# Four changes at once in a 12-layer attention and mixture kernel: early context rows, later waits for stores, another order in the unmasked attention, and every fourth batch loaded already transposed

### Which function is being tuned?

```
x = x + L0_xattn(norm(x), ctx)   # 16 heads; ends in x = LN(x + gelu(x @ ffW1) @ ffW2)
x = x + L0_attn(norm(x))
x = x + L0_ffn(norm(x))          # 8 experts, softmax gate, best two kept
x = x + L1_xattn(norm(x), ctx)   # q = x Wq; k, v = ctx Wkv; 16 heads of 16
                                 # softmax(q k^T/4 + (i - j) * w_rel[h]) v, then @ w_proj
x = x + L1_attn(norm(x))
x = x + L1_ffn(norm(x))          # attention, then 8 experts, best two kept
x = x + L2_xattn(norm(x), ctx)   # one head: Sim = x.w1 + ctx.w2 + (x*w3) ctx^T; softmax(Sim) ctx
x = x + L2_attn(norm(x))
x = x + L2_ffn(norm(x))          # two butterfly products and a gelu
x = x + L3_xattn(norm(x), ctx)   # one head: softmax(q k^T/16 + beta * fside) v
x = x + L3_attn(norm(x))
x = x + L3_ffn(norm(x))          # 16 routed experts and a shared one, silu gate
```

### What was edited?

1. *Early rows.* The context rows of the first two groups of `cross_single` are put among the loads of the layer norm ahead of it (`begin_rows`).
2. *Every fourth batch by load.* In `cross_single` batch 3 of each group is no longer transposed on TensorE and copied by DVE: a DMA brings it from `ctx_t`, the transposed context. Its scores are two matmuls per half (256 columns read with a stride of two, and one column). The rows are still loaded as before.
3. *New order in the unmasked attention.* TensorE makes scores of the next batch ahead of the turn, and values ahead of keys; DVE does the first half of the bias sum and maximum ahead of its copy of the turned probabilities.
4. *Later waits.* `gates` no longer waits for its store of the gate rows; the expert phase waits ahead of its first load of them. The butterflies' store is waited for in the layer norm behind it.

```
+def begin_rows(core, sb, ctx_rows, groups):
+    begun = [(sb(f"rows_early{g}", P, 4, 2, D), sb(f"last_early{g}", 4, D)) for g in range(groups)]
+    for g, (rows, last) in enumerate(begun):
+        core.pending += [(rows[:, :, :, :], ctx_rows[4 * g:4 * g + 4, 0:2 * P, :].rearrange("b (p c) f -> p b c f", c=2)),
+                         (last[:, :], ctx_rows[4 * g:4 * g + 4, 2 * P, :])]
+    return begun
...
 # l2_xattn (and the same in l3_xattn)
+    begun = begin_rows(core, sb, d["ctx"], 2)
     layer_norm(core, core.x, xn)
...
 # cross_attention, TensorE
             def batch(b, j, ahead):
+                if not masked and ahead >= 1:
+                    scores(b + 1, 1 - j)
                 turn(b, j, ahead)
-                if ahead >= 1:
+                if masked and ahead >= 1:
                     scores(b + 1, 1 - j)
-                if masked and ahead >= 1:
                     values(b + 1, 1 - j)
+                elif ahead == 2:
+                    values(b + 2, j)
                 if ahead == 2:
                     keys(b + 2, j)
-                    if not masked:
-                        values(b + 2, j)
                 results(b, j)
...
 # cross_attention, DVE
             def batch(b, j, ahead):
+                if not masked and ahead >= 1:
+                    tops(b + 1, 1 - j, 0)
                 dve.wait_ge(p_turned, START + b + 1)
...
                 if ahead >= 1:
-                    tops(b + 1, 1 - j)
+                    if masked:
+                        tops(b + 1, 1 - j, 0)
+                    tops(b + 1, 1 - j, 1)
...
 # cross_single, queue of SyncE
+                if g >= 2:
+                    sp.wait_ge(scores_ready, START + g - 1)
+                sp.dma_start(ctx_sb[g % 2][:, 3, :, :], ctx_t[4 * g + 3, :, :].rearrange("(k p) m -> p k m", p=P))\
+                  .then_inc(ready_in[g % 2], 16)
...
 # cross_single, TensorE, scores
                 for k in range(KC):
-                    for b in range(4):
-                        ins = pe.matmul(banks[32 * b:32 * b + 32, j, 0:M], q[:, k, tokens(g, b)],
-                                        ctx_sb[j][:, b, k, :], start=(k == 0), stop=(k == KC - 1))
+                    for b in range(3):
+                        pe.matmul(banks[32 * b:32 * b + 32, j, 0:M], q[:, k, tokens(g, b)], ctx_sb[j][:, b, k, :],
+                                  start=(k == 0), stop=(k == KC - 1))
+                for k in range(KC):
+                    pe.matmul(banks[96:P, j, 0:2 * P].rearrange("p (c n) -> p c n", c=2), q[:, k, tokens(g, 3)],
+                              ctx_sb[j][:, 3, k, 0:2 * P].rearrange("p (n c) -> p c n", c=2), start=(k == 0),
+                              stop=(k == KC - 1))
+                for k in range(KC):
+                    ins = pe.matmul(banks[96:P, j, 2 * P:M], q[:, k, tokens(g, 3)], ctx_sb[j][:, 3, k, 2 * P:M],
+                                    start=(k == 0), stop=(k == KC - 1))
...
 # gates
             sp.wait_ge(taken, START + 1)
-            sp.dma_start(gate_rows[0:E, :], gate_t[:, :]).then_inc(kept, 16)
-            sp.wait_ge(kept, START + 16 * (1 + shared))
+            sp.dma_start(gate_rows[0:E, :], gate_t[:, :]).then_inc(core.gates_kept, 16)
+            if shared:
+                sp.wait_ge(kept, START + 16 * shared)
...
 # experts_sum and experts_glu, ahead of the first gate loads
+            sp.wait_ge(core.gates_kept, 16 * core.gate_stores)
...
 # Butterflies.keep
-        queue.wait_ge(self.kept, 32)
...
 # l0_xattn
-    layer_norm(core, xn, core.x, (g3, b3), add=core.x)
+        layer_norm(core, xn, core.x, (g3, b3), add=core.x, stores=(aside.kept, 32))
```

More of the change, by code:

```diff
@@ L64, in __init__ @@
         self.eps = self.keep("eps", [P, 2])
+        self.gates_kept, self.gate_stores = ctx.enter_context(nc.semaphore("gates_kept")), 0
     def keep(self, name, shape, dt=F32):
@@ L119, in split_products, with layer_norm @@
     return ins
-def layer_norm(core, src, dst, scale_shift=None, add=None, jobs=(), mc=KC, parts=None):
+def layer_norm(core, src, dst, scale_shift=None, add=None, jobs=(), mc=KC, parts=None, stores=None):
     nc = core.nc
@@ L147, in layer_norm, with _ @@
         load_pending(core, block, loaded)
+        if stores is not None:
+            @block.sync
+            def _(sp):
+                sp.wait_ge(*stores)
         def spread_bank(t):
@@ L1392, in keys, with tops @@
                 nc.vector.tensor_copy(k_t[j][:, :, :], banks[:, 4:6, 0:M]).then_inc(k_ready, 1)
-            def tops(b, j):
+            def tops(b, j, h):
                 dve.wait_ge(scores_ready, START + b + 1)
@@ L1399, in tops @@
                     dve.wait_ge(p_turned, START + b - 1)
[L1400 to L1408, removed]
+                two_rows = slice(2 * h, 2 * h + 2)
+                s = banks[:, two_rows, 0:M]
+                if not masked:
+                    nc.vector.tensor_tensor(p[j][:, two_rows, :], s, bias[:, two_rows, :], ALU.add).then_inc(summed, 1)
+                    dve.wait_ge(summed, START + 2 * b + h + 1)
+                    s = p[j][:, two_rows, :]
+                nc.vector.tensor_reduce(neg[j][:, two_rows], s, AX, ALU.max, negate=True).then_inc(topped, 1)
             def own(b, j):
@@ L1445, in _, with cross_single @@
             keys(0, 0)
-            tops(0, 0)
+            tops(0, 0, 0)
+            tops(0, 0, 1)
             keys(1, 1)
             loop(dve, batch)
-def cross_single(core, q, out, ctx_rows, row_w, row_src, row_bias, phi=None, phi_w=None, tops=None, product=None):
+def begin_rows(core, sb, ctx_rows, groups):
[4 more added lines that the diff above has]
+    return begun
+def cross_single(core, q, out, ctx_rows, ctx_t, row_w, row_src, row_bias, phi=None, phi_w=None, tops=None, product=None,
+                 begun=()):
     nc = core.nc
-    CONST, DEEP, ITEMS = BLK - 1, 4, 5
+    CONST, DEEP, ITEMS = BLK - 1, 4, 4
     with ExitStack() as mem:
@@ L1461, in sb @@
             return [mem.enter_context(nc.sbuf_tensor(f"{name}{j}_{core.turn}", list(shape), F32)) for j in range(n)]
-        rows_sb, last_sb = sb("rows", P, 4, 2, D, n=DEEP), sb("last", 4, D, n=DEEP)
+        rows_sb = [r for r, _ in begun] + sb("rows", P, 4, 2, D, n=DEEP - len(begun))
+        last_sb = [r for _, r in begun] + sb("last", 4, D, n=DEEP - len(begun))
         ctx_sb = sb("ctx", P, 4, KC, M)
@@ L1467, in cross_single @@
         top, neg, total, inv, const = (sb(n, P, 1) for n in ("top", "neg", "total", "inv", "const"))
-        (block, rows_in0, rows_in1, rows_in2, rows_in3, phi_in0, phi_in1, ctx_made, ctx_act, ctx_dve, scores_ready,
+        (block, ready_in0, ready_in1, rows_in0, rows_in1, rows_in2, rows_in3, phi_in0, phi_in1, ctx_made, ctx_act, ctx_dve, scores_ready,
          const_ready, summed, topped, negated, exped, inverted, normed, p_turned, pt_ready, result_ready, om_ready,
          out_ready, out_taken) = mem.enter_context(
-            phase(core, "rows_in0", "rows_in1", "rows_in2", "rows_in3", "phi_in0", "phi_in1", "ctx_made", "ctx_act",
+            phase(core, "ready_in0", "ready_in1", "rows_in0", "rows_in1", "rows_in2", "rows_in3", "phi_in0", "phi_in1", "ctx_made", "ctx_act",
                   "ctx_dve", "scores_ready", "const_ready", "summed", "topped", "negated", "exped", "inverted",
@@ L1474, in cross_single @@
         rows_in, phi_in = [rows_in0, rows_in1, rows_in2, rows_in3], [phi_in0, phi_in1]
+        ready_in = [ready_in0, ready_in1]
         banks = core.banks8
@@ L1494, in _ @@
                     sp.wait_ge(result_ready, START + g - DEEP + 1)
[L1495 to L1498, removed]
+                if g >= len(begun):
+                    sp.dma_start(rows_sb[g % DEEP][:, :, :, :], ctx_rows[4 * g:4 * g + 4, 0:2 * P, :]
+                                 .rearrange("b (p c) f -> p b c f", c=2)).then_inc(rows_in[g % DEEP], 16)
+                    sp.dma_start(last_sb[g % DEEP][:, :], ctx_rows[4 * g:4 * g + 4, 2 * P, :])\
+                      .then_inc(rows_in[g % DEEP], 16)
+                if g >= 2:
+                    sp.wait_ge(scores_ready, START + g - 1)
+                sp.dma_start(ctx_sb[g % 2][:, 3, :, :], ctx_t[4 * g + 3, :, :].rearrange("(k p) m -> p k m", p=P))\
+                  .then_inc(ready_in[g % 2], 16)
                 if phi is not None:
@@ L1506, in item @@
             def item(g, n):
-                if n == 0:
-                    pe.wait_ge(rows_in[g % DEEP], START + 32 * (g // DEEP + 1))
-                if n < 2:
+                if n == 0 and g >= len(begun):
+                    pe.wait_ge(rows_in[g % DEEP], START + 32 * (g // DEEP + (g % DEEP >= len(begun))))
+                if n == 1:
                     if g >= 1:
-                        pe.wait_ge(ctx_dve, START + 2 * (g - 1) + n + 1)
-                else:
-                    pe.wait_ge(ctx_act, START + 3 * g + n - 1)
+                        pe.wait_ge(ctx_dve, START + g)
+                elif n or g:
```

(33 more changed lines are left out.)

### What did one profiled run look like?

The page is one execution under the profiler, slowest core; times in us unless marked ns, Lnnn a source line. Parts: engine busy times, 40 slices in busy tenths (PEclk is TensorE's granted clock), DMA queues, the critical chain, the costliest instruction groups (busy, mean ns, idle before and its releaser), DMA issues. The chain is left out here.

```text
span 3449.2 us, 92273 instructions
## 1 busy us (share of the span) xinstructions
PE 2982.3 (86%) x37027; PEld 2106.0 (61%) x37027; DVE 1996.2 (58%) x3687; ACT 1331.7 (39%) x2517; POOL 466.8 (14%) x738
## 2 busy tenths in 40 slices
PE   6779998988699997999987859698988979987999
PEld 3357774434377785777755427363574647765887
DVE  3656665946555554888846659563342545545666
ACT  2446663123254442555524420240351333423333
POOL 2223431010000001333313420000000000000000
PEclk8889999987799998999997979798989989998999
DMA  2021112300121102111100003140001520002332
GB/s 74 2 69 51 51 53 83 129 29 15 27 69 43 49 25 56 46 43 46 43 10 16 2 6 117 64 146 7 28 1 43 173 71 1 1 1 74 110 129 98
DMA packets 125843, 181.22 MB, mean 53 GB/s; under 512 B 19666, under 2 KB 94738, under 8 KB 121490
## 3 DMA queue, kind: packets, MB, share of 16 engines
q1 hardware_dynamic: 125620, 178.02, 16.7%
HBM read 171.21 MB, written 4.68 MB: 51 GB/s over the span
## 5 line engine op out<-in xcount | busy, mean ns | idle before, releaser
L117 PE MATMUL banks<-x_high,w_high 128*128 128x512 f32 x800 | 319.4, 399 | 38.7 <-DVEq L2059 12.8
L272 POOL TENSOR_TENSOR diag<-sb_ident,rstd 128x512 f32<-128x512 f32 x68 | 70.8, 1041 | 1892.8 <-DVE rstd L309 1892.8
L117 PE MATMUL banks<-x_high,w_low 128*128 128x512 f32 x800 | 315.2, 394 | 0.0
L117 PE MATMUL banks<-x_low,w_high 128*128 128x512 f32 x800 | 315.1, 394 | 0.0
L108 DVE TENSOR_TENSOR h_low<-h,h_high 128x512 fp32r<-128x512 f32 x232 | 159.7, 692 | 187.0 <-ACT h L1985 109.4
L232 ACT ACTIVATE sq<-cen 128x1024 f32<-128x1024 f32 x68 | 71.9, 1057 | 424.9 <-DVE cen L279 424.9
L117 PEld LDWEIGHTS banks<-x_high,w_high 128*128 128x128 f32 x800 | 152.2, 190 | 89.4 <-issue 18.0
L117 PE MATMUL banks<-ctx_high,w_high 128*128 128x258 f32 x512 | 159.1, 311 | 35.9 <-DVE pt L1431 18.2
L117 PEld LDWEIGHTS banks<-x_high,w_low 128*128 128x128 f32 x800 | 152.1, 190 | 33.1
L117 PEld LDWEIGHTS banks<-x_low,w_high 128*128 128x128 f32 x800 | 152.5, 191 | 29.0
L1283 PE MATMUL banks<-sb_ident,p 128*128 128x128 f32 x1024 | 140.4, 281 | 33.1 <-DVE k_t L1392 17.5
(11 more groups left out here) (451 smaller groups left out, 7165.8 us busy)
## 6 DMA issues: line engine op xcount, KB each, us to landing
ctx<-in_ctx_t SPq DMA_DIRECT2D x128, 257.0 KB, 2.7
rows<-in_ctx SPq DMA_DIRECT2D x32, 1024.0 KB
gate<-scratch_gates SPq DMA_DIRECT2D x36, 512.0 KB, 4.1
gate<-scratch_gates SPq DMA_DIRECT2D x16, 1024.0 KB
w<-in_L_ffn_Wgu SPq DMA_DIRECT2D x36, 256.0 KB, 2.7
w<-in_L_ffn_w SPq DMA_DIRECT2D x16, 512.0 KB, 5.5
q<-in_L_ffn_up_weights SPq DMA_DIRECT2D x7, 1024.0 KB, 4.6
q<-in_L_ffn_down_weights SPq DMA_DIRECT2D x7, 1024.0 KB, 4.6
```

What stands on the lines that cost most here:

```text
L117: ins = pe.matmul(to, w, x, start=(n == 0), stop=(n == last))
L272: nc.gpsimd.tensor_tensor(diag[:, t % 2, :, :], bcast(core.ident[:, :], 4), bcast(rstd[:, 4 * t:4 * t + 4], P, 2), ALU.mult).then_inc(diag ...
```

### How long did it take before?

| what | value |
|---|---|
| time, median of 3 runs | 3455.43 us (3450.46 to 3456.03) |
| profiled execution: its own time, its span | 3451.22 us, 3449.2 us |
| PE, DVE, ACT, POOL busy | 2982.3, 1996.2, 1331.7, 466.8 us |
| stretch 1340 to 1700 us (almost all L1_xattn): PE, DVE, ACT busy | 319.24, 272.44, 199.72 of 360 us |
| stretch 2242 to 2328 us (inside L2_xattn): PE, DVE, ACT busy | 84.77, 52.19, 37.58 of 86 us |
| DMA in those two stretches | 50 and 146 GB/s |

### Did it help?

The edit saved 1.4% of the run time.

The changed kernel took 3403.53 us (median of 4 runs, 3397.64 to 3408.91); the kernel before took 3454.79 us in the same comparison. That is 51.3 us less. The ratio of the two kernels is 0.9857, 95% interval 0.9842 to 0.9873, so the change makes it 1.4% faster. The profiled executions have spans of 3395.7 us and 3449.2 us, 53.5 us apart; that of the changed kernel is the fastest of its four.

The account below looks back on a forecast made before the run. TensorE was taken to bound the unmasked attention and L2_xattn; 12 us there, 27 us in cross_single and 9 us at the stores sum to 48 us, giving 3407 us, 8 times in 10 between 3382 and 3430 us.

Parts of the forecast that it names:

- 27 us in cross_single: L2 and L3 cross_single: first-row wait of 17.1 us gone less 2 us, transposes 20 us less, batch 3's scores 8 us more.
- 12 us in the unmasked attention: Unmasked attention: covering the copy of the turned probabilities gives 18 us, less a new wait of about 0.1 us a batch.
- 9 us at the stores: Gate and butterfly stores leave the barriers: 2 us from each of three expert phases, 4 us for butterflies, part lost in L1_ffn.
- 20 us of transposes: cross_single: 128 of 512 transposes go, a quarter of their 79.5 us, or 20 us.
- 8 us for its scores: cross_single: batch 3 no longer runs beside the other three, up to 0.417 us in each of 32 groups, taken as 0.25.
- 17.1 us of waits: cross_single: the wait of 17.1 us for the first rows goes, as they come during the layer norm.
- 2 us granted back for the first transposed batch: cross_single: 2 us lost again for the first transposed batch, against the 17.1 us wait that goes.
- the way to a slower kernel: DVE delays k_t over 0.8 us a batch; early rows hold up L3's projection 10 us: near 3463 us; slower 0.04.
- 18 us for the covered copy: Unmasked attention: values ahead of keys cover DVE's copy of the turned probabilities, 0.29 us a batch, 18 us over 64.
- a new wait on k_t: Unmasked attention: only the results, 0.74 us, separate keys from scores needing k_t's 0.68 us copy; about 0.1 us a batch.
- 4 us for the butterflies: The butterfly store leaves its barrier, which gives 4 us.
- 5 us for the gates: Gate stores leave the barriers: 2 us from each of three expert phases, part lost in L1_ffn, where the gate is wanted at once.

### Why was the prediction right?

The forecast was 3407 us from 3455 us, the sum of 27 us in cross_single, 12 us in the unmasked attention and 9 us at the stores. The kernel took 3403.5 us, and by stages of the two traces the three gave 31.2, 10.3 and 9.8 us. **The main cause is cross_single, the attention of L2 and L3, which TensorE bounds: with its first rows loaded during the layer norm and a quarter of its transposes gone it takes 31.2 us less in its two layers.** In the other traces of kernels with these two changes it is 28 to 31 us less. With the early rows alone undone the stages took 15.8 us more, with the loaded fourth batch alone undone 18.5 us more. That the sum came so near is in part luck: the mechanisms named were there, but the terms below missed in both directions, and the misses offset each other.

1. *The fourth batch by load: forecast 20 us of transposes less 8 us for its scores, 12 us.* In the loop this held. The period fell from 6.16 to 5.87 us in L2 and from 6.33 to 5.87 us in L3, over 13 periods each 9.8 us. The 20 us, a quarter of the busy time, was too much: four transposes hold TensorE for 0.43 to 0.50 us, 14 to 16 us over 32 groups, since their busy times overlap. That TensorE's work is what counts was tested by itself: with the batch still loaded but its four transposes made as well, for nobody, the period rose to 6.31 and 6.45 us. L3 gained more because there the fourth of the five items in a group had also waited for ScalarE to free its bank: before, the eight transposes of two items took 1.26 us there in place of 1.09 us.

   What the sum missed is the filling of the pipeline, up to the first output. With the batch transposed and copied by DVE it took 21.3 and 21.4 us, with the batch loaded 16.1 and 17.4 us. It stayed short (17.6 and 15.7 us) with the useless transposes made, so it isn't their time. Nor is it waiting: TensorE was idle in it for 1.4 and 2.5 us with the batch transposed, and for 1.2 and 3.1 us with it loaded. It is TensorE's clock, 0.57 and 0.68 against 0.74 and 0.80. The length times the share of the clock that was not granted is an estimate of what that costs. For the two fillings together it is 16.0 us with the batch transposed and 7.6 us in the changed kernel, 8.4 of the 9.2 us. It was 16.7 us in the kernel before, 14.2 us with only the early rows undone, and 3.5 to 9.1 us in four more traces with both changes. That both changes act on the same loss would also explain why undoing them one by one, 15.8 and 18.5 us, adds up to 3 us more than the two gave together. Why the clock stays low for longer is open.

2. *Its scores: forecast up to one matmul length per group, taken as 0.25 us.* Measured 0.20 us. The batch's matmuls ran beside the other three, though they stand behind them in the program; the extra time is its two one-column matmuls, 0.19 us. The Trainium skill's page TensorEngine Tiling (Array Packing), section Tiling Modes, says that tiles of the array work independently and may run matmuls in parallel; the trace agrees, with starts 0.04 to 0.06 us apart.

3. *Early rows: forecast 17.1 us of waits less 2 us.* 15.8 us by the run that undid them, but made up otherwise. Only 11.2 us of waiting goes, since 6.3 us of idle time that the load had hidden stays. The rest is in the filling, at a lower clock without the early rows: 0.57 in place of 0.74 in L2, 0.67 in place of 0.80 in L3, near the lower of TensorE's two levels of 1.2 and 2.4 GHz. Other traces with the early rows have 0.68 to 0.79 and 0.80 to 1.00, and the kernel before had 0.68 and 0.57, so how much of the gain this is differs from trace to trace. Of the 2 us granted back for the first transposed batch, 0.6 to 0.8 us of waiting came in L3 and none in L2. The 2 MB of early rows did not hold up the projection in L3's layer norm, which took 35.6 us before and 35.2 us after; the way to a slower kernel that the forecast built on it did not come.

4. *The unmasked attention: forecast 18 us for the covered copy, less 6 us for a new wait on k_t, 12 us.* 10.3 us came, and 8.5 to 11.7 us went when the order was put back. Two terms were off and offset each other. The new wait, for DVE's copy of the keys, is 24.1 us over 64 batches, 0.38 us a batch: not the 0.1 of the sum, and well under the 0.8 of the forecast's way to a slower kernel. The idle time before the turn (TensorE's transposing of the probabilities), 14.3 us in this stage, was left out of the sum as staying, and fell to 1.5 us. The scores that now come first are what waits for k_t: only the results (0.74 us) stand between the keys and them. Values ahead of keys alone, with scores and DVE left in the old order, took 381.7 us, against 385.1 to 388.3 us for the whole new order and 396.8 us for the old one; per batch that is 5.69, 5.77 and 5.94 us. So the step that the forecast named carries all of the gain, 14 to 15 us of the 18 by itself, and the rest of the reordering cost some 5 us.

5. *The stores: forecast 4 us for the butterflies, 5 us for the gates.* The butterflies gave 8.0 us: 4.1 us of wait, and 3.9 us because the layer norm behind it starts at 2.4 GHz (granted clock 1.00) after 1.3 us of idle time, where it started at 0.54 after 5.4 us. With that wait alone put back both came back. The Trainium skill's page TensorE: Matmul & The Clock Gate, section "What's actually happening", says that the gate passes half of the pulses or all, by how busy the engine has been; the levels in these rows agree.

   The gates gave 1.8 us by the two traces, and hardly that: over the seven traces of kernels with the later wait, their three stages together took between 1.8 us less and 0.2 us more than before. The step that failed is to take 2 us off the path for each of the three. The idle time ahead of each expert phase does fall by 2.0 to 2.2 us, as a pair from L3 shows, before and after:

```profile
3146.38 0.79 PE L117 MATMUL banks<-x_high,w_high 128*128 128x512 f32 x1 [5.44 <-DVEq L2287]
```

```profile
3091.63 0.63 PE L118 MATMUL banks<-x_high,w_high 128*128 128x512 f32 x1 [3.28 <-DVEq L2320]
```

   But the wait for the store has only moved to the head of the expert phase's loads. From the start of the store's issue to the next load it is 2.5 us in L0 after the change (941.50 to 943.97), as it was to the end of the phase before (950.47 to 952.93). The Trainium skill's page DMA: Bandwidth & Descriptors, section "Anatomy of one DMA — SWDGE (gpsimd) path", gives about 2 us of fixed cost per transfer that GpSimd issues, most of it the receipt of the write; this store is issued by SyncE, and its time is of the same size. What needs those loads comes later by nearly as much. In L0 that is the first activation, which waits for its bias and gate: it starts 5.6 us after the phase's first matmul (953.68) before, and 7.6 us after it (942.66) in the changed kernel:

```profile
959.29 0.69 ACT L1981 ACTIVATE h_high<-banks,b 128x512 fp32r<-128x512 f32 x1 [18.04 <-DMA gate<-scratch_gates]
```

```profile
950.28 0.69 ACT L2013 ACTIVATE h_high<-banks,b 128x512 fp32r<-128x512 f32 x1 [18.16 <-DMA gate<-scratch_gates]
```

   In L1 TensorE's lead over the first gated output grows from 4.7 to 6.4 us. In L3 the second expert's weights are issued behind the wait, and its first matmul comes 10.3 us after the phase's first in place of 9.0 us. The expert phases themselves are 1.1 to 3.2 us longer in all seven traces, in L0 as in L1 and L3. No run undid the gates' wait alone.

### What carries over to other kernels?

Where an engine is busy all through a loop, a cut in its instructions can be summed per period, by the distance from one instruction to the next and not by busy time; here that came out at 0.30 us for a measured 0.29 us. The filling of the pipeline has to be looked at by itself, as the clock there can cost more than the waits. An idle time that ends at a barrier is worth more than its length when TensorE comes out of it at half its clock (8.0 us for a wait of 4.1 us), and less when another idle time stands hidden behind it (11.2 us for 17.1 us). A wait that moves to the next phase gives nothing where that phase's first work hangs on it. When several steps of a reordering come together, try each alone: here one gave all. And look at the same stage in several traces before a difference of 2 us is read.

### What was not expected of the hardware?

- The 4.1 us of a store's wait cost another 3 to 4 us through TensorE's clock: eight 128x512 matmuls took 6.64 and 6.67 us at a granted clock of 0.54 in the two traces with the wait, and 3.67 us in the six without it, with a clock of 1.00.
- The clock over the same filling of the same code differs between traces: in L3, 114 matmuls behind an idle time of 1.26 us had a granted clock of 0.80 in three traces and 1.00 in one, and the filling took 16.8 to 17.4 us and 14.7 us.
- Matmuls of the fourth column tile started beside those of the other three though the program has them behind all of these; the 256 columns read with a stride of two went at about 0.24 us per step (2242.71, 2242.95, 2243.19), the 257 contiguous ones at 0.22 us (2242.65, 2242.87, 2243.09).
